# A batch loop written out, expert routing begun a batch earlier, and row sends spread thinner

### Which function is being tuned?

```python
xn = _layernorm(x)                                    # (8, 512, 128)
# attention
q, k, v = proj(W_Q), proj(W_K), proj(W_V)             # 16 heads of 8
q, k = q * cos + _rotate_half(q) * sin, k * cos + _rotate_half(k) * sin
attn = softmax(einsum('bhqd,bhkd->bhqk', q, k) / sqrt(8))
a = einsum('bld,ed->ble', merge(attn @ v), W_O)
# experts
w, idx = top_k(softmax(xt @ Wg.T), 2)                 # xt: 4096 rows of xn
w = w / (w.sum(-1, keepdims=True) + 1e-20)
h = silu(xt @ W1[e].T) * (xt @ W3[e].T)               # 352 hidden
out = x + a + sum(w * (h @ W2[e].T))
```

### Which lines change?

The loop over batches becomes a list of all batches for each engine. Routing is done for `ROUTE` = 3 and not 4, its choice of experts in six pieces and not four, its search for slots in eight and not four. The sends, three a step from batch 5 step 3 to step 9 and from batch 6 step 1 on, become two, two, two and one a step, from batch 4 step 7 to step 11, in batch 5 from step 0 to step 11, in all of batch 6, and in batch 7 until the 64 are done.

```diff
-LOOPED = B - 4
 LATE = 2
-ROUTE = B - LATE - 2
+ROUTE = B - LATE - 3
...
-ROUTED_AT = STEPS + 2
-
-SEND_STEPS = [(b, s) for b in range(ROUTE + 1, B) for s in range(STEPS)
-              if (b, s) > (ROUTE + 1, 2) and not (ROUTE + 1, 10) <= (b, s) <= (ROUTE + 2, 0)]
-PER_STEP = 3
+ROUTED_AT = STEPS + 6
+
+
+SENDS, _n = {}, 0
+for _b in range(ROUTE + 1, B):
+    for _s in range(STEPS):
+        if (_b, _s) > (ROUTE + 1, ROUTED_AT - STEPS) and (_s < 12 or _b >= B - 2):
+            _m = min((2, 2, 2, 1)[_s % NT], 2 * TILES - _n)
+            if _m > 0:
+                SENDS[(_b, _s)] = range(_n, _n + _m)
+                _n += _m
...
-            for b in (-2, -1):
+            for b in range(-2, B):
                 for s in range(STEPS):
-                    step(b, s, 0)
-            for s in range(5):
-                step(0, s, 0)
-            with eng.Fori(0, LOOPED // 2) as it:
-                for u in (0, 1):
-                    for s in range(5, STEPS):
-                        step(u, s, it * 2)
-                    for s in range(5):
-                        step(u + 1, s, it * 2)
-            for b in range(LOOPED, B):
-                for s in range(5 if b == LOOPED else 0, STEPS):
                     step(b, s, 0)
...
-                if 8 <= r < 12:
-                    choose((r - 8) // 2, (r - 8) % 2)
+                if 8 <= r < 14:
+                    choose((r - 8) // 3, (r - 8) % 3)
...
-                if ROUTED_AT - 4 < r <= ROUTED_AT:
-                    find_slots(r - ROUTED_AT + 3)
+                if ROUTED_AT - 8 < r <= ROUTED_AT:
+                    find_slots(r - ROUTED_AT + 7)
...
-                if (b, s) in SEND_STEPS:
-                    send(SEND_STEPS.index((b, s)))
+                if (b, s) in SENDS:
+                    send(SENDS[(b, s)])
...
-                for n in range(i * PER_STEP, min((i + 1) * PER_STEP, 2 * TILES)):
+                for n in some:
```

More of the change, by code:

```diff
@@ L70 @@
 PER_BATCH = len(USES)
-LOOPED = B - 4
 LATE = 2
-ROUTE = B - LATE - 2
+ROUTE = B - LATE - 3
 USES.append((14, "B", "count", 0))
-ROUTED_AT = STEPS + 2
-SEND_STEPS = [(b, s) for b in range(ROUTE + 1, B) for s in range(STEPS)
-              if (b, s) > (ROUTE + 1, 2) and not (ROUTE + 1, 10) <= (b, s) <= (ROUTE + 2, 0)]
-PER_STEP = 3
+ROUTED_AT = STEPS + 6
[7 more added lines that the diff above has]
+                _n += _m
+assert _n == 2 * TILES
 EXPERTS_AT = 6
@@ L984, in scores, with choose @@
                 then(nc.vector.tensor_tensor(r_s[:], r_e[:], over_e(r_sum[:]), ALU.mult))
-            def choose(k, half):
+            def choose(k, third):
                 one_hot = (r_first, r_second)[k]
-                if half == 0:
+                if third == 0:
                     dve.wait_ge(consts, CONSTANTS)
@@ L992, in choose @@
                     then(nc.vector.tensor_tensor(r_eq[:], r_s[:], over_e(r_top[:, k, :]), ALU.is_equal))
+                    return
+                if third == 1:
                     then(nc.vector.tensor_tensor(r_eq[:], r_eq[:], over_t(io_e[:]), ALU.mult))
+                    then(nc.vector.tensor_reduce(r_at[:], by_tile(r_eq[:]), axis=AX.X, op=ALU.min))
                     return
-                then(nc.vector.tensor_reduce(r_at[:], by_tile(r_eq[:]), axis=AX.X, op=ALU.min))
                 then(nc.vector.tensor_tensor(one_hot[:], over_t(io_e[:]), over_e(r_at[:]), ALU.is_equal))
@@ L1017, in find_slots @@
                     then(nc.vector.tensor_tensor(r_cmp[:], over_t(n_e[:]), over_e(io_n[:]), ALU.is_gt))
+                if share == 1:
                     then(nc.vector.tensor_reduce(tl_e[:], r_cmp[:], axis=AX.X, op=ALU.add))
                     then(nc.vector.tensor_tensor_scan(tinc_e[:], tl_e[:], r_zero[:, 0:E], 0.0, ALU.add, ALU.add))
-                if share == 1:
+                if share == 2:
                     then(nc.vector.tensor_tensor(off_e[:], tinc_e[:], tl_e[:], ALU.subtract))
@@ L1023, in find_slots @@
                                                         op1=ALU.subtract))
+                if share == 3:
                     dve.wait_ge(misc_emptied, ORDER[(ROUTE, "count", 0)] + 1)
@@ L1026, in find_slots @@
                     then(nc.vector.tensor_tensor(r_cmp[:], r_first[:], r_cum[:], ALU.mult))
-                if share == 2:
+                if share == 4:
                     then(nc.vector.tensor_reduce(slot_f[:, 0, :], by_tile(r_cmp[:]), axis=AX.X, op=ALU.add))
                     then(nc.vector.tensor_tensor(r_cmp[:], r_second[:], r_cum[:], ALU.mult))
+                if share == 5:
                     then(nc.vector.tensor_reduce(slot_f[:, 1, :], by_tile(r_cmp[:]), axis=AX.X, op=ALU.add))
                     nc.vector.tensor_copy(slot[:], slot_f[:]).then_inc(slots_known, 1)
-                if share == 3:
+                if share == 6:
                     then(nc.vector.tensor_tensor(
@@ L1037, in find_slots @@
                         ALU.is_ge))
+                if share == 7:
                     then(nc.vector.tensor_reduce(ex_f[:], ex_cmp[:], axis=AX.X, op=ALU.add))
@@ L1208, in step, with send @@
                     combine_some()
-            def send(i):
-                for n in range(i * PER_STEP, min((i + 1) * PER_STEP, 2 * TILES)):
+            def send(some):
+                for n in some:
                     k, t = n // TILES, n % TILES
```

### What does the profiler show before the change?

How to read it: one execution, slowest core, us unless ns; L and a number is a source line. 1 busy time by engine, 2 the same in 40 slices (tenths; PEclk the granted TensorE clock), 3 DMA queues, 4 the chain that set the end, 5 groups by cost and what they waited for, 6 DMA issues and landing times.

```text
span 707.3 us, 13346 instructions
## 1 busy us (share of the span) xinstructions
PE 584.5 (83%) x3580; PEld 260.0 (37%) x3581; DVE 493.7 (70%) x874; ACT 399.0 (56%) x845; POOL 256.2 (36%) x404
## 2 busy tenths in 40 slices
PE   4457888888868889887878888588899999999783
PEld 2231222322312222231222222112588888888522
DVE  6968788788758878779998888278444444444375
ACT  1004766776756776676667677277444444444481
POOL 4341006105103402500627765771134434444341
PEclk9755999999989999899999999599999999999896
DMA  6774053541641363351163046110122122122184
GB/s 169 158 157 74 3 101 86 95 100 46 124 86 28 91 132 56 90 91 32 27 145 98 24 122 147 49 51 10 47 61 56 56 59 59 55 57 57 42 217 125
DMA packets 63941, 58.05 MB, mean 82 GB/s; under 512 B 7196, under 2 KB 59932, under 8 KB 62348
## 3 DMA queue, kind: packets, MB, share of 16 engines
q1 hardware_dynamic: 59576, 48.63, 31.0%
q0 software_dynamic: 4320, 8.89, 4.0%
HBM read 28.78 MB, written 28.32 MB: 81 GB/s over the span
## 4 chain that ended last, share of the span: by engine, by line
PE 57%; DVE 14%; ACT 8%; issue 7%; POOL 6%; DMA 4%; SPq 2%; DVEq 0%; ACTq 0%; POOLq 0%
PE ps L592 13%; PE ps L625 12%; PE ps L549 10%; PE ps L646 7%; DVE negm L912 6%; POOL slots L1225 6%; ACT probs L718 5%; PE ps L500 3%; PE ps L635 3%; PE ps L562 3%; ACT ctx_sb L758 2%; DMA k_st<-terms 1%; DVE rope_a L897 1%; DVE x_sb L1057 1%; PE ps L479 1%
## 5 line engine op out<-in xcount | busy, mean ns | idle before, releaser
L912 DVE TENSOR_REDUCE negm<-ps 128x2 f32<-128x1024 f32 x256 | 309.9, 1221 | 90.8 <-PE ps L562 87.2
L718 ACT ACTIVATE probs<-ps 128x512 f32<-128x512 f32 x512 | 282.0, 599 | 145.4 <-PE ps L549 137.7
L549 PE MATMUL ps<-q_st,k_st 51*128 51x512 bf16 x512 | 174.9, 402 | 33.9 <-ACT probs L718 28.3
L562 PE MATMUL ps<-k_st,q_st 48*128 48x512 bf16 x512 | 172.5, 414 | 14.2 <-DVE negm L912 14.1
L592 PE MATMUL ps<-probs,v_st 128*32 128x512 f32 x1024 | 144.8, 639 | 2.2 <-ACT ctx_sb L758 1.3
L549 PEld LDWEIGHTS ps<-q_st,k_st 51*128 51x128 bf16 x512 | 36.4, 94 | 202.5 <-ACT probs L718 161.7
L1247 POOL DMA_INDIRECT results<-v_stage,y_to x71 | 68.0, 958 | 110.9 <-DVE v_stage L1077 108.2
L625 PE MATMUL ps<-w_sb,xn 128*128 x284 | 97.5, 466 | 0.0
L1084 DVE TENSOR_TENSOR parts<-rest,ps 128x352 f32<-128x352 f32 x71 | 37.0, 521 | 80.6 <-PE ps L625 79.8
L1167 POOL CAST msplit<-negm 128x16 bf16<-128x16 f32 x32 | 6.8, 213 | 238.4 <-DVE negm L912 238.4
L780 ACT COPY parts<-ps 128x256 f32<-128x256 f32 x71 | 26.4, 372 | 87.4 <-PE ps L635 87.4
(11 more groups left out here) (152 smaller groups left out, 550.5 us busy)
## 6 DMA issues: line engine op xcount, KB each, us to landing
terms<-parts SPq DMA_DIRECT2D x32, 192.0 KB, 2.8
q_st<-terms SPq DMA_DIRECT2D x16, 384.0 KB, 6.2
k_st<-terms SPq DMA_DIRECT2D x16, 384.0 KB, 9.5
slots<-blank SPq DMA_DIRECT2D x12, 387.0 KB, 6.4
xt<-slots SPq DMA_DIRECT2D x71, 64.5 KB, 1.8
terms<-parts SPq DMA_DIRECT2D x32, 128.0 KB, 2.6
w_sb<-in_w SPq DMA_DIRECT2D x16, 176.0 KB
x_sb<-in_x SPq DMA_DIRECT2D x8, 256.0 KB, 4.9
```

Source lines behind the costliest of these rows:

```text
L549: nc.tensor.matmul(score_bank(b, s, j), k_st[par][own, h // 2, kb * P:(kb + 1) * P], q_st[par][own, h // 2, :], start=True, stop=True).the ...
L562: last = nc.tensor.matmul(ps_m[:, 2 * half + hh, :], q_st[mb][own, 2 * mg + pr, qb * P:(qb + 1) * P], k_st[mb][own, 2 * mg + pr, :], start ...
L718: nc.scalar.activation(probs[:, n % 8, :], score_bank(b, s, j), ACT.Exp, scale=float(HD) ** -0.5).then_inc(probs_made, 1)
L912: nc.vector.tensor_reduce(negm[:, g % 2, qb, 2 * pr:2 * pr + 2], ps_m[:, 2 * half:2 * half + 2, :], axis=AX.X, op=ALU.max, negate=True).th ...
```

### What were the times without the change?

| what | value |
|---|---|
| time, median of 3 runs (lowest to highest) | 710.04 us (709.34 to 712.38) |
| the profiled execution's own time | 709.09 us |
| its span | 707.3 us |
| TensorE busy | 584.5 us (83%) |
| VectorE busy | 493.7 us (70%) |
| ScalarE busy | 399.0 us (56%) |
| GpSimd busy | 256.2 us (36%) |
| chain that ended last: TensorE, VectorE, ScalarE | 57%, 14%, 8% of the span |
| chain: issue, GpSimd, DMA | 7%, 6%, 4% |
| chain: the sends alone (line 1225) | 6% |
| stretch 236.0 to 293.7 us (batch 3) | 57.7 us, TensorE busy 50.43, granted clock 0.99 |
| stretch 355 to 413 us (batch 5) | 58.0 us, GpSimd busy 34.75, granted clock 0.97 |

### Did it help?

Change in run time: -3.2%.

The changed kernel takes 685.82 us (684.33 to 689.76, 4 runs) beside 709.69 us for the kernel before; the ratio is 0.9683, interval 0.9649 to 0.9717. The profiled execution took 686.57 us, its span is 684.7 us.

What follows compares the result with a forecast made beforehand. Before the experts, TensorE and ScalarE passing work back and forth were taken to bound a step, at 2.94 us. Terms of -5.5, -11, -1 and +0.5 us summed to -17 us: 693 us, 686 to 701 in 8 of 10 cases.

Steps and rivals of the forecast that it cites:

- The sends in batch 6: Batch 6, no projections left: thinner sends bring it from 65.6 us to 54 us, counted as -11 us.
- its plain work: Batch 6: sixteen steps of 2.94 us, 47 us, with context and output work estimated at 51 us.
- the wait for the first 32 sends: GpSimd's idling until the first 32 sends land, 4.61 us before; in batch 6 step 1, holding the next split some 3 us.
- GpSimd's load there: New GpSimd work in batch 6: 28 sends (35 us), the same wait, five splits (6 us), about 48 us; it fits.
- The loop: Jump back in batch 2 step 5: writing the loop out removes a 5.47 us issue piece, about -5.5 us.
- The routing: Routing cost batch 4 about 3.6 us; in smaller pieces in batch 3 it still costs 2 to 3: -1 us.
- the sends moved into batches 4 and 5: Batches 4 and 5: the moved sends mostly use GpSimd's idle time, +0.5 us.
- The rival, splits held up in nine groups: Batches 4 to 6: each group's split held up 3 us, uncaught, 27 us, giving 720 us; chance of slower 0.03.

### Why was the prediction right on the direction and held its range only just?

The main cause of the measured outcome is the number of row sends in a group of four steps. With the changed kernel's sends put back to three a step in their old places, and all else left changed, the kernel took 701.01 us and not 685.82, and its batch 6, the seventh of eight sequences, 64.7 us and not 49.2. GpSimd executes its list in order. Once in each group it also splits the maxima that TensorE waits for, and twelve sends and a split take 16.4 us where the other engines need 12.3 us a group. So the split comes late, and TensorE waits for it in every such group. Seven sends and a split take 10 us, and GpSimd waits for VectorE instead. Starting the sends early, but at three a step, took 700.64 us: the early start makes room, and the thinning uses it. Thinner sends without the early start were not run.

- **The sends in batch 6, forecast at -11 us.** The mechanism was right: GpSimd's queue set the batch. The size was too small. Batch 6 came out at 49.2 us, not 54: its plain work was put at 51 us and came to 49, and the wait for the first 32 sends was charged with 3 us, though it shrank from 4.61 to 1.58 us, and its group was just 0.2 us longer than the next. (GpSimd's load there was added up to 48 us; its parts of 35, 4.6 and 6 make 46, and either fits.) Batch 7's first group, which had been catching up, took 2.9 us longer than before, which the forecast left out. Against the kernel with the old sends the term is 15 us by the medians, 14 by the ratios (0.9875 to 0.9683).
- **The loop, forecast at -5.5 us.** This step failed. The idle piece went as foreseen (the group that held it fell from 19.3 to 13.5 us), but with the loop written out alone the kernel took 708.04 us beside 709.36, a ratio of 0.9961 (0.9922 to 1.0000): some 3 us by the ratio, and from nothing to the full 5.5 by its interval. The forecast booked the removed idle time as gained and put the stretches around it at nothing. In the traces of all five kernels with the loop written out (the changed one and four variants), batches 1 and 2 take 115.1 to 115.4 us together where they took 118.1, and batch 0 takes 0.3 to 2.5 us more. The profiled execution of the loop written out alone, the slowest of ten, shows TensorE's clock rising about 5 us later in batch 0, and at 0.57 to 0.75 of full speed for 5 us where batch 2 begins, 1.00 before; ahead of that the four layer-norm instructions on VectorE, for which TensorE waits, take 2.50 us instead of 2.25. They are not the cause by themselves: with the early sends at three a step they took 2.51 us at the same place, and the clock stayed at 1.00. Whether straight code or chance brings the falls stays open. The Trainium skill, "Advanced Engine Details and Errata", section "Control Flow Timing", puts an unconditional branch at about 51 ns; the trace shows 5.47 us at the jump, so by that figure the branch alone is not what was paid there. What filled that gap was not tried.
- **The routing, forecast at -1 us, with +0.5 us for the sends moved into batches 4 and 5.** This step was mis-sized. Between the loop written out alone (708.04 us) and the changed kernel with old sends (701.01 us), which differ in the routing's place and pieces, lie 7 us, 6 by the ratios. The forecast priced the routing by batch 4 against a stretch of batch 3 that was cut two microseconds too long (57.7 us; from split to split it is 55.4) and that held a layer norm, which batch 4 has not. Without routing, batch 4 takes 53.9 us, so the routing cost it 7.4 us and not 3.6, and batch 5 another 3.2. In batch 3, in smaller pieces, it costs some 5 us. Cutting it larger again, still in batch 3, took 692.13 us and 4 us more in batches 3 and 4, so the greater part of this gain came from the smaller pieces.
- **The rival, splits held up in nine groups, 720 us.** It did not come: in groups of seven sends GpSimd waits 2.4 us or more for VectorE ahead of the split, save once behind the wait in batch 6. With twelve a group it does come, as the run with the early start and three a step showed.
- **The range, 686 to 701 us.** The sum of -17 us became -24 by the medians and -22.5 by the ratio; the median of 685.82 us lies a hair below the range, and the ratio times the time before, 687.5 us, within it. By the ratios the loop, the routing and the sends came to 2.8, 6.1 and 13.6 us. That the range held is in part luck: the loop's miss hid part of the two underestimates. Also, 2.4 us of the 22.6 between the two profiled spans lie behind batch 7's first group, where no term of the forecast stands and no run shows that the change brings them: TensorE's granted clock as the experts begin was 0.83 before and 1.00 after.

### What carries over to other kernels?

An engine that works in order and carries side work is to be budgeted by the interval of the work that others wait for: side work per interval plus the urgent piece must stay below the interval. How it was dealt over the steps within the interval did not show in these traces, as the sends ran in one go behind the split. In this kernel one crowded interval was absorbed by look-ahead (with the old sends, batch 5 held one of 16.1 us, the next took 11.1, and the batch lost nothing); several in a row were not. Price a piece of work by the same stretch with and without it, cut at the same event, and don't book a removed stall as gained until the neighbouring stretches have been looked at.

### What did the runs show of the hardware that was not expected?

- The landing of the sends went with how densely they were issued: GpSimd's idle time ahead of the second 32 was 2.53 to 6.12 us in the four kernels with twelve a group, and 1.39 and 1.58 us in the two with seven. That the density is the cause is not shown, as the place of the wait moved too. The row of a send ends after 0.96 us all the same. The Trainium skill, "Perfetto Trace Analysis", section "DMA Instruction — SWDGE (GPSIMD)", says that the profiler ends such an instruction when its descriptors are made, not when the data has moved; the trace agrees, since the instruction that needs the landing came 1.39 to 6.12 us behind the last row.
- At a jump back over two batches of straight code TensorE, VectorE and ScalarE each stood still for 5.4 to 5.8 us, and TensorE restarted at a granted clock of 0.50.
- While TensorE waited for late splits, its granted clock over batch 6 was 0.84 to 0.87; with the splits on time it was 1.00. So a stretch bound by GpSimd also ran its matmuls slower: TensorE was busy there for 47.7 us with the old sends and for 41.9 us with the new ones.
